# The last gate rows and up rows share one block of the looked-up table, one chain of matmuls and one bank

### Which function is being tuned?

```python
xn = _layernorm(x, axis=-1)                    # x: (8, 256, 256)
s = attention(xn, Wq, Wk, Wv, Wo, betas)       # 16 heads, segments of 64, delta rule
# feed-forward, INTER = 688
gate = einsum('bsh,oh->bso', xn, lut[gate_idx])  # (688, 256)
up = einsum('bsh,oh->bso', xn, lut[up_idx])      # (688, 256)
h = silu(gate) * up
g = silu(einsum('bsh,oh->bso', h, lut[down_idx]))  # (256, 688)
return x + s * g
```

### What does the change do?

The last tile of up rows goes into partitions 64 to 111 of the table columns that hold the last tile of gate rows in partitions 0 to 47. One chain of matmuls then gives both: gate in partitions 0 to 63 of the bank, up in partitions 64 to 127. The table gets 256 columns narrower (4352 for 4608, so a chunk is 544 columns for 576), and the last fill of gate and up has two pieces for four. The transposes of gate and up weights wait for six stored chunks where they waited for all eight; those of the down weights wait for all eight; ScalarE waits for all eight ahead of the first gate.

```diff
--- before.py
+++ after.py
@@ -59,7 +59,10 @@
     NJ = -(-INTER // P)
     JR = INTER - (NJ - 1) * P
     IP = NJ * P
-    NW = 2 * NJ * D + NC * IP
+    NU = NJ - 1
+    ND = (NJ + NU) * D
+    NW = ND + NC * IP
+    assert JR <= SEG
     LW = NW // NHP
     assert LW * NHP == NW and NB % 2 == 0
 
@@ -195,7 +198,7 @@
         block = ctx.enter_context(nc.Block())
 
         K_, Q_, V_ = range(3)
-        NFT_GU = 2 * NJ * NC // 4
+        NFT_GU = NJ
         NFT = NFT_GU + NC * NJ // 4
 
         def swapped(t):
@@ -218,24 +221,27 @@
 
             return (pj[1], sx[0])[f % 2] if f < NFT_GU else cb[f % 2]
 
-        def ft_source(f):
-
-            pieces = []
-            for i in range(4 * f, 4 * f + 4):
-                if i < 2 * NJ * NC:
-                    pieces.append(looked_f[:, i * P:(i + 1) * P])
-                else:
-                    j, c = divmod(i - 2 * NJ * NC, NC)
-                    base = 2 * NJ * D + c * IP + j * P
-                    pieces.append(looked_f[:, base:base + P])
-            return pieces
+        def ft_pieces(f):
+
+            if f < NFT_GU:
+                return [i * P for i in range(4 * f, min(4 * f + 4, (NJ + NU) * NC))]
+            return [ND + c * IP + j * P for j in range(2 * (f - NFT_GU), 2 * (f - NFT_GU) + 2) for c in range(NC)]
+
+        def ft_chunks(f):
+
+            return -(-(max(ft_pieces(f)) + P) // LW)
+
+        def ft_in(f):
+
+            n = len(ft_pieces(f)) * P
+            return ft_bank(f)[:, 0:n].rearrange("p (j c i) -> p j c i", c=NC, i=P)
 
         def ft_target(f, gu, dn):
 
-            if 4 * f < 2 * NJ * NC:
+            if f < NFT_GU:
                 m, j = divmod(2 * f, NJ)
-                return gu[:, m, :, j * P:(j + 2) * P].rearrange("p c (j i) -> p j c i", i=P)
-            j = 2 * f - 2 * NJ
+                return gu[:, m, :, j * P:min(j + 2, NJ - m) * P].rearrange("p c (j i) -> p j c i", i=P)
+            j = 2 * (f - NFT_GU)
             return dn[:, j:j + 2, :].rearrange("p j (c i) -> p j c i", i=P)
 
 
@@ -266,10 +272,10 @@
                 at = m * NJ * D
                 sp.dma_start(looked[:, at:at + (NJ - 1) * D].rearrange("p (j d) -> p j d", d=D),
                              idx[0:(NJ - 1) * P, :].rearrange("(j p) d -> p j d", p=P)).then_inc(idx_loaded, 16)
-                sp.dma_start(looked[0:JR, at + (NJ - 1) * D:at + NJ * D], idx[(NJ - 1) * P:INTER, :])\
+                sp.dma_start(looked[m * SEG:m * SEG + JR, (NJ - 1) * D:NJ * D], idx[(NJ - 1) * P:INTER, :])\
                   .then_inc(idx_loaded, 16)
             for c in range(NC):
-                at = 2 * NJ * D + c * IP
+                at = ND + c * IP
                 sp.dma_start(looked[:, at:at + INTER], down_idx[c * P:(c + 1) * P, :]).then_inc(idx_loaded, 16)
             sp.wait_ge(idx_loaded, 16 * (4 + NC))
 
@@ -536,7 +542,7 @@
             def weights_out(fills):
                 for f in fills:
                     act.wait_ge(ft_done, f + 1)
-                    copy(ft_target(f, gu_hi, dn_hi), ft_bank(f)[:, :].rearrange("p (j c i) -> p j c i", j=2, c=NC))\
+                    copy(ft_target(f, gu_hi, dn_hi), ft_in(f))\
                         .then_inc(ft_hi_out, 1)
 
             def gate(t, j):
@@ -611,6 +617,7 @@
                     wo_round(1)
                 fill(3)
                 if not front:
+                    act.wait_ge(looked_out, 16 * NHP)
                     gate(0, 0)
                 other((4,))
                 queries(2, 0)
@@ -803,18 +810,21 @@
                 for f in fills:
                     dve.wait_ge(ft_hi_out, f + 1)
                     nc.vector.tensor_tensor(ft_target(f, gu_lo, dn_lo),
-                                            ft_bank(f)[:, :].rearrange("p (j c i) -> p j c i", j=2, c=NC),
+                                            ft_in(f),
                                             ft_target(f, gu_hi, dn_hi).bitcast(fp32), ALU.subtract).then_inc(ft_out, 1)
 
             def hidden(t, j):
                 dve.wait_ge(gate_out, t * NJ + j + 1)
-                dve.wait_ge(up_done, t * NJ + j + 1)
+                if j < NU:
+                    dve.wait_ge(up_done, t * NU + j + 1)
 
                 dve.wait_ge(h_lo_done, t * NJ + j + 1)
 
-                nc.vector.tensor_tensor(h_f[:, j % 2, :].rearrange("p (q g e) -> p g q e", q=QB, e=RE),
-                                        sx[j % 2][:, :].rearrange("p (g q e) -> p g q e", q=QB, e=RE),
-                                        gate_s[:, j % 2, :].rearrange("p (g q e) -> p g q e", q=QB, e=RE), ALU.mult)\
+                rows = slice(0, P if j < NU else SEG)
+                up = (sx[j % 2][:, :] if j < NU else pj[j % 2][SEG:P, :])
+                nc.vector.tensor_tensor(h_f[rows, j % 2, :].rearrange("p (q g e) -> p g q e", q=QB, e=RE),
+                                        up.rearrange("p (g q e) -> p g q e", q=QB, e=RE),
+                                        gate_s[rows, j % 2, :].rearrange("p (g q e) -> p g q e", q=QB, e=RE), ALU.mult)\
                   .then_inc(h_done, 1)
 
             def step(hp, t, last=False):
@@ -1049,8 +1059,8 @@
             def turn_weights(fills):
 
                 for f in fills:
-                    if f == 0:
-                        pe.wait_ge(looked_out, 16 * NHP)
+                    if f in (0, NFT_GU):
+                        pe.wait_ge(looked_out, 16 * (NHP if f else ft_chunks(NFT_GU - 1)))
                     if f == 0:
                         pe.wait_ge(proj_out, 6 * NHP * NB)
                     elif f == 1:
@@ -1059,8 +1069,8 @@
                         pe.wait_ge(ft_out, f - 1)
                         if NFT_GU <= f < NFT_GU + 2:
                             pe.wait_ge(app_read, 6 + 6 * NHP * NB)
-                    for n, piece in enumerate(ft_source(f)):
-                        done = nc.tensor.transpose(ft_bank(f)[:, n * P:(n + 1) * P], piece, ident[:, :])
+                    for n, at in enumerate(ft_pieces(f)):
+                        done = nc.tensor.transpose(ft_bank(f)[:, n * P:(n + 1) * P], looked_f[:, at:at + P], ident[:, :])
                     done.then_inc(ft_done, 1)
 
             def tokens(part, c, t, b):
@@ -1076,7 +1086,7 @@
                 cols = slice(j * P, (j + 1) * P)
 
                 pe.wait_ge(h_done, t * NJ + j + 1)
-                for m in parts:
+                for m in parts if j < NU else (0,):
                     out_, ready = ((pj[j % 2], gate_done), (sx[j % 2], up_done))[m]
                     for b in range(BPB):
                         for c in range(NC):
```

### Where does the old version spend its time?

The page is one execution under the profiler, slowest core; times in us unless marked ns, Lnnn a source line. Parts: engine busy times, 40 slices in busy tenths (PEclk is TensorE's granted clock), DMA queues, the critical chain, the costliest instruction groups (busy, mean ns, idle before and its releaser), DMA issues.

```text
span 951.5 us, 19525 instructions
## 1 busy us (share of the span) xinstructions
PE 883.7 (93%) x6180; PEld 804.5 (85%) x6180; DVE 677.7 (71%) x1697; ACT 558.7 (59%) x1290; POOL 658.6 (69%) x463
## 2 busy tenths in 40 slices
PE   4979999999989998999899999999999998889997
PEld 3768988898979897989798988898898887789997
DVE  7867786878787877788688868887888776533222
ACT  4766666667566656666666657665666564432332
POOL 4499959877787778777877796869785999022223
PEclk9999999999999999999999999999999999799999
DMA  7400001000100010001000100010000000000111
GB/s 228 128 1 1 2 28 39 0 0 0 64 1 0 0 64 1 0 0 64 1 0 0 63 1 0 0 63 1 0 0 25 0 1 1 13 23 23 33 44 56
DMA packets 20698, 23.17 MB, mean 24 GB/s; under 512 B 1600, under 2 KB 18336, under 8 KB 20640
## 3 DMA queue, kind: packets, MB, share of 16 engines
q1 hardware_dynamic: 20640, 22.57, 7.6%
HBM read 15.75 MB, written 2.10 MB: 19 GB/s over the span
## 4 chain that ended last, share of the span: by engine, by line
PE 54%; DVE 13%; POOL 11%; issue 10%; ACT 10%; DMA 1%; DVEq 0%; ACTq 0%; POOLq 0%; SPq 0%
PE cb L1154 6%; PE pj L988 6%; PE pj L990 5%; PE pj L989 5%; POOL hit L356 5%; PE sx L988 4%; PE sx L989 4%; PE sx L990 4%; PE cb L1166 4%; PE sx L1035 3%; POOL w_acc L361 3%; DVE delta L844 2%; ACT k_raw L452 2%; ACT r_x L511 2%; DVE sig L792 2%
## 5 line engine op out<-in xcount | busy, mean ns | idle before, releaser
L356 POOL TENSOR_SCALAR hit<-idx_now,small 128x576 f32<-128x576 int32 x128 | 294.5, 2301 | 9.4
L361 POOL TENSOR_TENSOR w_acc<-w_acc,hit 128x576 f32<-128x576 f32 x128 | 185.0, 1445 | 13.5 <-POOL hit L356 0.5
L586 ACT ACTIVATE att_mem<-cb,small 64x128 f32<-64x128 f32 x256 | 92.7, 362 | 65.1 <-DVE delta L844 60.5
L988 PE MATMUL pj<-xT_hi,w_hi 128*128 128x512 f32 x256 | 113.2, 442 | 13.0 <-ACT r_x L511 11.2
L370 POOL TENSOR_TENSOR v_first<-v,beta 64x256 f32<-64x256 f32 x64 | 48.4, 757 | 81.5 <-ACT v L452 49.6
L990 PE MATMUL pj<-xT_hi,w_lo 128*128 128x512 f32 x256 | 102.0, 398 | 0.0
L989 PE MATMUL pj<-xT_lo,w_hi 128*128 128x512 f32 x256 | 101.3, 396 | 0.0
L445 POOL TENSOR_TENSOR hT_lo<-h_f,hT_hi 128x512 fp32r<-128x512 f32 x24 | 32.4, 1353 | 98.4 <-ACT hT_hi L452 98.4
L844 DVE SCALAR_TENSOR_TENSOR delta<-cb,small,vb 64x128 f32<-64x128 f32 x256 | 89.6, 350 | 11.7
L879 DVE TENSOR_TENSOR attT_lo<-tr,attT_hi 128x512 fp32r<-128x512 f32 x64 | 70.1, 1117 | 35.4 <-ACT attT_hi L452 35.3
L521 ACT ACTIVATE prob<-sx,small 128x128 f32<-128x128 f32 x256 | 75.1, 409 | 30.4 <-DVE small L798 30.4
(11 more groups left out here) (145 smaller groups left out, 2628.7 us busy)
## 6 DMA issues: line engine op xcount, KB each, us to landing
idx_now<-looked SPq DMA_DIRECT2D x8, 288.0 KB, 2.5
looked<-w_acc SPq DMA_DIRECT2D x8, 288.0 KB, 2.4
xn<-in_L_attn_x SPq DMA_DIRECT2D x4, 512.0 KB, 7.9
w_raw<-in_L_attn_Wk SPq DMA_DIRECT2D x8, 256.0 KB, 3.0
w_raw<-in_L_attn_Wq SPq DMA_DIRECT2D x8, 256.0 KB, 3.4
w_raw<-in_L_attn_Wv SPq DMA_DIRECT2D x8, 256.0 KB, 4.0
xn<-in_L_attn_Wo SPq DMA_DIRECT2D x1, 2048.0 KB, 9.5
x_in<-in_L_attn_x SPq DMA_DIRECT2D x16, 128.0 KB, 2.6
```

The source lines that it names most:

```text
L356: nc.gpsimd.tensor_scalar(hit[:, k % 2, :], idx_now[:, :], float(k), lut_bc[:, k:k + 1], ALU.is_equal, ALU.mult).then_inc(hit_done, 1)
L361: nc.gpsimd.tensor_tensor(w_acc[:, :], w_acc[:, :], hit[:, k % 2, :], ALU.add).then_inc(acc_done, 1)
L586: done = nc.scalar.activation(att_mem[rows, h, seg - 1, :], cb[h][rows, b * V1:b * V1 + DK], ACT.Copy, scale=r_den[rows, h, b:b + 1])
L988: mm(out_, a_hi, b_hi, start=first, stop=False)
```

### How long did it take before?

| what | value |
|---|---|
| median of three runs | 952.02 us (949.31 to 953.7) |
| the profiled execution, its own time | 953.37 us |
| its span in the profile | 951.5 us |
| PE busy | 883.7 us, 93% |
| DVE busy | 677.7 us, 71% |
| POOL busy | 658.6 us, 69% |
| ACT busy | 558.7 us, 59% |
| L356, POOL compare of the look-up, 128 times | 294.5 us, 2301 ns each |
| L361, POOL add of the look-up, 128 times | 185.0 us, 1445 ns each |

### What happened to the run time?

Run time went down by 2.7%.

The changed kernel took 926.48 us (median of 6 runs, 925.56 to 927.36) against 951.58 us for the kernel before (6 runs): ratio 0.9728, 95% interval 0.9713 to 0.9744. That is 25.1 us, twice the 12.4 us forecast. The profiled execution of after took 925.57 us with a span of 923.8 us; that of before 953.37 us with 951.5 us, so the two traces lie 27.7 us apart, somewhat more than the medians.

A forecast was written before the change was run, and what follows sets the result against it. The prediction took TensorE to bound the kernel. Its terms, -5.3 (feed-forward), -5.8 (last attention step), -0.3 (narrower fill) and -1.0 (clock), summed to -12.4 us, giving 939.6 us, range 935.5 to 943.0.

The forecast's parts named there:

- TensorE is busy for 95 of 100 us and GpSimd for 77, so the shorter look-up gives little: Middle of the kernel: TensorE busy 95.26 of 100 us, GpSimd 77.25, so 544 columns for 576 should give little; no term.
- Little until the last turn: Look-up on GpSimd: its shortening should give little until the last turn; the sum has no term for that turn.
- The last attention step: Wait of 6.8 us for the last chunk's store goes; sig_k's transpose begins at about 808.8 for 814.59: -5.8 us.
- The feed-forward blocks: Four blocks each lose twelve matmuls of 0.119 us, 5.7 us; less a 0.4 us stall, net -5.3 us.
- the stall of 0.4 us: Feed-forward blocks: 0.4 us charged for a short stall ahead of the very last down product.
- Clock and narrower fill: Last attention step: narrower last fill saves about 0.3 us; a better clock after the wait counts 1 us.
- ScalarE's new wait for all chunks: Ahead of the first gate, long after the last store lands: costs nothing.

### Why was the prediction too small?

The forecast was 12.4 us faster, 939.6 us, range 935.5 to 943.0; measured were 25.1 us, 926.48 us. The main cause of the gain beyond the forecast is the shorter look-up on GpSimd, 544 columns a chunk for 576. With the look-up widened to 576 columns again, the changed kernel took 938.71 us, 12.2 us more; with the look-up cut to 544 columns and nothing else, the kernel before took 938.15 us, 14.5 us less than its 952.68.

- **"TensorE is busy for 95 of 100 us and GpSimd for 77, so the shorter look-up gives little": this is the step that failed.** The shares are right, and the conclusion doesn't follow. Part of TensorE's idle time was where GpSimd reached the path, by way of VectorE: TensorE idles 4.33 us in a round of four attention steps before and 3.14 after. While a GpSimd add with two inputs runs, VectorE's sig operations, which read two SBUF tensors, stand still: one of 0.41 us took 1.63 us and ended 0.28 us behind the add; `mem` waited behind it, and TensorE waited 1.55 us for `mem`. Over 60 to 800 us of the kernel before, 46 sig operations (sig_k among them) began inside an add, and 42 of them ran longer than undisturbed, by 1.13 us on average; the 99 that began inside a compare ran 0.04 us longer on average, 8 of them 0.4 us and none until the compare's end. What those in adds lost adds up to 47 us in the kernel before, 29 in the changed kernel and 1 in the kernel with one-input work. With 544 columns the adds end earlier against TensorE's steps, and the round fell from 98.83 to 97.46 us. With the adds replaced by one-input work of the same length it fell to 95.79 us, though GpSimd was busy for longer: in the rounds it is the overlap that costs, not GpSimd's lateness.
- **The Trainium skill** ("SBUF — State Buffer", Who interferes with whom) has a rule that bears on this: a VectorE instruction with two SBUF inputs contends with a GpSimd instruction that reads SBUF, and the port pair that the two share is an exclusive lock. For the adds the trace agrees (1.63 us for 0.41). For the compares, which read SBUF too, with one int32 input, it doesn't: a sig operation that begins inside one lost 0.04 us on average.
- **The last round was named but not priced.** "Little until the last turn" stands in the forecast, and the sum holds no term for that turn. In two of its steps GpSimd does five look-ups where the rounds before have four and three, and TensorE waits for GpSimd's v_first, 2.9 us before and 1.2 after. The two steps ahead of the last one took 52.04 us before and 48.73 after, 3.3 us less; 1.0 us of that is clock (0.97 before, 1.00 after), as the changed kernel widened to 576 columns took 51.03 us at 1.00. With one-input work in place of the adds, slightly longer in all, they took 54.18 us, and the wait was 5.2 us.
- **The second attention step was given no term either.** GpSimd was busy for 26.79 of its 27.89 us, and it took 25.69 us after, 2.2 us less (granted clock 0.94 and 1.00); with the changed kernel widened it took 27.93 us, at 0.94 again.
- **The last attention step: 5.8 us forecast, 6.0 us in the traces.** Going behind the removed wait was right: of its 6.8 us not all could be won, since VectorE's two subtractions and the two fills stood next. With the wait for all eight stored chunks put back alone, the changed kernel took 931.77 us, 5.3 us more.
- **The feed-forward blocks: 5.3 us forecast, 5.8 us in the traces.** 48 matmuls went, 0.120 us each; the stall of 0.4 us charged ahead of the last down product didn't come.
- **Clock and narrower fill: 1.3 us forecast, 1.0 us in the traces.** From the transpose of sig_k to the first loop matmul it was 32.47 us and is 31.47. The clock did come back sooner: a stretch of 13.7 us at 1.2 GHz (806.5 to 820.1 us before) is 3.4 us long after (793.6 to 797.0). Little of it reached the end; that this stretch mostly waits for VectorE and ScalarE is the likely reason, not a shown one.
- **ScalarE's new wait for all chunks** cost nothing visible, as forecast.

From the last step's score matmul on, forecast and traces agree, 12.4 against 12.8 us; all of the miss lies ahead of it, where the forecast put zero and the traces have 15.0 us. Of these, 2.1 us are no part of the look-up's length: the changed kernel widened to 576 columns reached this matmul at 798.96 us, the kernel before at 801.06. 1.0 us of that is the lower clock just named, and 0.5 us lies around a stretch of 3.4 us at 1.2 GHz at 168 us that only the trace of the kernel before has there. The medians lie 25.1 us apart where the traces lie 27.7.

The other 12.9 us, 544 columns against 576 in the otherwise same kernel, fall in three places: 2.2 us in the second attention step, 8.4 us in the rounds and 2.3 us in the two steps ahead of the last. What stays open is how much of the 8.4 us is the holds alone: that holds cost time in the rounds is shown by the kernel without them (3.0 us a round), and that the shorter look-up wins its 1.4 us a round by meeting fewer and shorter ones is argued, from the 47 us of held time that became 29 and from the timelines.

### What carries over to other kernels?

A mean share of 77% doesn't put an engine off the path. Look for instructions of another engine that take longer than their own shortest duration, and at what runs beside them: here the same VectorE operation took 0.41 or 1.63 us, and the longer one stood in front of a wait of TensorE. When work on a helper engine is shortened, price each stretch in which TensorE isn't at 100%, the first and last rounds of a loop too, where the helper's load differs. When a wait is removed, go to the next condition of every instruction behind it; that part of the forecast, 5.8 us, was 6.0 in the traces.

### What did the runs show of the hardware?

- A GpSimd add with two SBUF inputs (1.44 us, 576 columns) held VectorE operations with two SBUF inputs until behind its own end: 0.41 us for 128x384, 0.28 us for 128x256, 0.15 us for 128x128. A GpSimd subtraction with two int32 inputs (1.14 us) held one too, which ran 1.39 us for 0.55. The profile shows such a hold as busy time of VectorE. VectorE operations that read PSUM and one SBUF tensor (`mem`, on line 831) began inside adds 21 times and lost 0.01 us.
- A GpSimd compare with one int32 input didn't hold them (0.04 us on average, 99 times). The other way round it isn't symmetric: the compare that began at 649.55 us in the changed kernel, while sig_k still ran, took 2.54 us for 2.11, so the compare itself can be held.
- So on this kernel one-input work of the same length in place of GpSimd's adds was worth 3.0 us in 98.8 us, more than the 1.4 us that came with 6% less of the two-input work.
